# The carried-in decays loaded over two queues, thirteen warm-up products, and new orders of transfers and calls in a recurrent layer with experts and an MLP

**Trace summary.** The page is one execution under the profiler, slowest core; times in us unless marked ns, Lnnn a source line. Parts: engine busy times, 40 slices in busy tenths (PEclk is TensorE's granted clock), DMA queues, the critical chain, the costliest instruction groups (busy, mean ns, idle before and its releaser), DMA issues.

```text
span 88.5 us, 1549 instructions; the slowest of 8 cores (85.3 to 88.5 us)
## 1 busy us (share of the span) xinstructions
PE 83.2 (94%) x511; PEld 67.1 (76%) x511; DVE 53.6 (61%) x125; ACT 48.6 (55%) x115; POOL 41.6 (47%) x40
## 2 busy tenths in 40 slices
PE   3968999999999999999999999999999999999970
PEld 1316978898899989987689875998898887445960
DVE  2065070999999699999999996655912020030331
ACT  2313325949999999968915759878700041305210
POOL 0040500880096589456999999579602021400000
PEclk9999999999999999999999999999999999999999
DMA  0979999996079998999999999999997000000002
GB/s 15 298 142 246 298 324 377 313 294 251 19 222 254 276 233 293 300 207 225 185 364 430 348 308 312 318 343 321 359 333 307 4 0 11 0 0 0 0 0 59
DMA packets 4407, 19.01 MB, mean 215 GB/s; under 512 B 496, under 2 KB 1456, under 8 KB 3248
## 3 DMA queue, kind: packets, MB, share of 16 engines
q1 hardware_dynamic: 4016, 18.64, 69.5%
q10 hardware_dynamic: 384, 0.28, 1.0%
HBM read 18.75 MB, written 0.16 MB: 214 GB/s over the span
## 4 chain that ended last, share of the span: by engine, by line
PE 89%; DMA 4%; DVE 3%; POOL 1%; issue 1%; DVEq 0%
PE bank L1019 13%; PE bank L1009 8%; PE bank L1079 8%; PE bank L1119 8%; PE bank L1102 7%; PE bank L983 7%; PE bank L1057 4%; PE bank L1031 4%; PE bank L1047 4%; DMA x_sb<-in_x 4%; PE bank L975 4%; PE bank L1135 4%; PE bank L976 3%; PE bank L977 3%; PE bank L1067 2%; PE bank L1092 2%
## 5 line engine op out<-in xcount | busy, mean ns | idle before, releaser
L353 DVE SCALAR_TENSOR_TENSOR acc<-bank,pack_b,acc 128x255 f32<-128x255 f32 (+2 forms) x36 | 15.0, 473 | 3.1 <-ACT acc L647 2.3
L1019 PE MATMUL bank<-wgu_sb,xr 128*128 128x352 f32 x40 | 12.7, 459 | 0.0
L856 POOL TENSOR_TENSOR acc<-acc,last_tap 128x506 f32<-128x506 f32 x6 | 7.6, 1271 | 9.0 <-DVE acc L353 9.0
L865 POOL TENSOR_TENSOR wx_lo<-wx_sb,wx_hi 128x512 fp32r<-128x512 f32 x6 | 7.6, 1277 | 5.9 <-ACT wx_hi L721 5.9
L647 ACT ACTIVATE acc<-bank,pack_b 128x256 f32<-128x256 f32 x16 | 8.9, 571 | 2.2 <-PE bank L983 2.1
L871 POOL TENSOR_TENSOR m<-m,s_own 128x512 f32<-128x512 f32 x8 | 10.1, 1276 | 0.0
L1019 PEld LDWEIGHTS bank<-wgu_sb,xr 128*128 128x128 f32 x40 | 7.2, 190 | 3.2
L369 DVE TENSOR_TENSOR_SCAN m<-m,bank 128x512 f32<-128x512 f32 x8 | 9.4, 1204 | 0.0
L1009 PE MATMUL bank<-xrT,wz_sb 128*128 128x128 f32 x64 | 7.6, 275 | 0.0
L1009 PEld LDWEIGHTS bank<-xrT,wz_sb 128*128 128x128 f32 x64 | 7.4, 192 | 0.0
L975 PE MATMUL bank<-xrT_hi,wx_hi 128*128 128x256 f32 x24 | 7.4, 308 | 0.0
(11 more groups left out here) (130 smaller groups left out, 164.4 us busy)
## 6 DMA issues: line engine op xcount, KB each, us to landing
wgu_sb<-in_wgu SPq DMA_DIRECT2D x5, 704.0 KB, 11.2
wz_sb<-in_wz SPq DMA_DIRECT2D x2, 1024.0 KB, 14.0
m<-decay_rows SPq DMA_DIRECT2D x2, 1024.0 KB, 11.5
wo_sb<-in_wo SPq DMA_DIRECT2D x2, 1024.0 KB, 24.2
mi_sb<-in_mi SPq DMA_DIRECT2D x2, 1024.0 KB, 25.5
wd_sb<-in_wd SPq DMA_DIRECT2D x1, 1792.0 KB, 22.0
wx_sb<-in_wx SPq DMA_DIRECT2D x3, 512.0 KB, 10.0
cp<-decay_rows SPq DMA_DIRECT2D x2, 512.0 KB, 17.8
```

The source lines that it names most:

```text
L353: ins = dve.scalar_tensor_tensor(a, pb[:, jj * SEQ:jj * SEQ + SEQ - s], conv_w[:, tile, TAPS - 1 - s:TAPS - s], a, ALU.mult, ALU.add)
L1019: ins = pe.matmul(pb[:, 0:BLK], xnT[:, k, :], w[:, gu, k, :], start=(k == 0), stop=(k == KH - 1))
```

**Old kernel.**

| what | value |
|---|---|
| time, median of 3 runs | 90.26 us (89.92 to 90.69) |
| profiled execution, its own time | 90.31 us |
| its span, slowest core (core 3) | 88.5 us |
| spans of cores 0 to 7 | 87.5, 85.3, 85.5, 88.5, 88.0, 85.5, 86.3, 86.0 us |
| granted TensorE clock, cores | 0.996 to 1.000 |
| busy on core 3: TensorE, VectorE, ScalarE, GpSimd | 83.2, 53.6, 48.6, 41.6 us |
| bytes moved on core 3 | 19.01 MB, 215 GB/s over the span |

**Computes.**

```python
xn = layernorm(x)
# recurrent layer
r  = rmsnorm(xn, ln1_w)
z, xBC, dt = split(r @ in_proj_w.T, [2048, 2048 + 128, 32])
xBC = silu(causal_conv(xBC, taps=4) + conv_b)         # x: 32 heads of 64; B, C: 64 states each
dt  = softplus(dt + dt_bias)
h_t = exp(-exp(A_log) * dt_t) * h_(t-1) + dt_t * x_t * B_t        # over 256 tokens
y_t = h_t @ C_t + D * x_t
y   = rmsnorm(y * silu(z), mnorm_w) @ out_proj_w.T
x1  = xn + y
gate, up = split(rmsnorm(x1, ln2_w) @ mlp_in_w.T, 2)              # 1024 each
s   = x1 + (silu(gate) * up) @ mlp_out_w.T
# experts: 8 of width 176, the best 2 weighted, and one shared of width 352
w   = top2(sigmoid(xn @ gate_w.T)), normalised, times 2.5
e   = sum over experts of w * ((silu(xn @ wg.T) * (xn @ wu.T)) @ wd.T) + the shared one
out = x + s * silu(e)
```

**Change tried.** The constant tile is filled by GpSimd (128 columns) in place of VectorE (512 columns), the warm-up products read one column of it broadcast to 512, and thirteen of them stand before the transposes in place of ten. `cp` comes back half on SyncE's queue and half on ScalarE's, whose call waits for the stored decay rows as SyncE's does. The loads, and the calls of all four compute engines, stand in a new order, and `FILL_ORDER` is rewritten for it (left out here). The products, their sizes and the bytes moved stay the same, but for the warm-up.

```diff
-WARM = (10, 2)
+WARM = (13, 2)
...
             def load_carried():
+
                 sp.wait_ge(decays_out, 2 * 16)
-                for a in range(2):
-                    heads = slice(a * HEADS // 2, (a + 1) * HEADS // 2)
-                    sp.dma_start(cp[HD * a:HD * a + HD, :, :].rearrange("p j t -> p (j t)"),
-                                 decay_rows[1, heads, :].rearrange("h t -> (h t)").partition_broadcast(HD)).then_inc(carried_in, 16)
+                heads = slice(0, HEADS // 2)
+                sp.dma_start(cp[0:HD, :, :].rearrange("p j t -> p (j t)"),
+                             decay_rows[1, heads, :].rearrange("h t -> (h t)").partition_broadcast(HD)).then_inc(carried_in, 16)
...
-            load_gu(0)
+            load_gu(1)
             load_wz(0)
             load_wx(4)
+            load_gu(0)
+            load_gu(2)
+            load_decays(0)
             load_wz(1)
-            load_decays(0)
-            load_gu(1)
-            load_gu(2)
+            load_carried()
             load_decays(1)
-            load_carried()
             load_gu(3)
+            load_wo(0)
             load_gu(4)
-            load_wo(0)
             load_wo(1)
             load_wd()
             load_mi(0)
+            load_mo()
             load_mi(1)
-            load_mo()
             for half in range(2):
                 cols = slice(half * P, half * P + P)
                 reached(sp, "out_ready", half + 1)
@@ -409,7 +409,6 @@
                     gate(dve, q)
 
...
             corrected_log()
             finish_dt()
             log_decay()
...
-            sigmoid_sum()
             tap(1, 1)
+            tap(1, 2)
             sigmoid()
+            tap("bc", 1)
             best()
-            tap(1, 2)
             best_index()
+            tap("bc", 2)
             best_weight()
-            tap("bc", 1)
             tap(1, 3)
-            tap("bc", 2)
-            prefix_weight()
+            tap("bc", 3)
+            best_masks()
             tap(2, 1)
             tap(2, 2)
-            best_masks()
-            tap("bc", 3)
             both_masks()
-            weigh_x(0)
-            expert_weights()
             tap(3, 1)
             tap(3, 2)
+            expert_weights()
+            expert_hidden(1)
             tap(4, 1)
+            prefix_weight()
             tap(4, 2)
+            weigh_x(0)
+            tap(5, 1)
+            tap(5, 2)
+            expert_hidden(0)
             scan(0)
             scan(1)
+            expert_hidden(2)
             scan(2)
-            expert_hidden(0)
-            tap(5, 1)
-            tap(5, 2)
+            scan(3)
+            weigh_x(1)
+            scale_carried(0)
             tap(6, 1)
-            weigh_x(1)
             tap(6, 2)
-            scan(3)
+            tap(7, 1)
+            tap(7, 2)
+            scale_carried(1)
             scan(4)
-            tap(7, 1)
+            gated(0)
+            weigh_x(2)
             scan(5)
-            expert_hidden(1)
-            tap(7, 2)
-            scale_carried(0)
-            weigh_x(2)
-            scan(6)
-            scale_carried(1)
-            gated(0)
-            scan(7)
-            expert_hidden(2)
+            gated(1)
             scale_carried(2)
             weigh_x(3)
-            gated(1)
+            scan(6)
+            gated(2)
+            scale_carried(3)
+            scan(7)
             expert_hidden(4)
             expert_hidden(3)
-            gated(2)
-            scale_carried(3)
             gated(3)
             scale_last_out()
             variance_g()
             residual()
+            variance_1()
             place_x1()
-            variance_1()
             mlp_hidden(0)
             mlp_hidden(1)
             result(0)
...
+            def load_carried():
+                act.wait_ge(decays_out, 2 * 16)
+                heads = slice(HEADS // 2, HEADS)
+                act.dma_start(cp[HD:P, :, :].rearrange("p j t -> p (j t)"),
+                              decay_rows[1, heads, :].rearrange("h t -> (h t)").partition_broadcast(HD)).then_inc(carried_in, 16)
+
             def place_bc():
                 pb = await_full(act, "sb")
                 made(act.activation(s_own[:], pb[:, 0:P], ACT.Copy), "sb_ready")
@@ -789,62 +794,63 @@
             first_tap(0)
             high_part_wx(2)
             high_part_wx(3)
+            score_exp()
             first_tap(1)
+            decays()
             high_part_wx(4)
-            score_exp()
-            decays()
             first_tap("bc")
+            silu_conv(0)
             high_part_wx(5)
             first_tap(2)
-            silu_conv(0)
+            first_tap(3)
+            silu_conv("bc")
             silu_conv(1)
-            first_tap(3)
-            high_part_wx(7)
-            scale_x(0)
-            silu_conv("bc")
+            silu_z(1)
+            gate_silu(1)
+            high_part_wx(6)
             first_tap(4)
-            silu_conv(2)
-            high_part_wx(6)
             place_eye()
-            silu_z(0)
-            gate_silu(0)
-            silu_conv(3)
             place_bc()
             first_tap(5)
+            high_part_wx(7)
+            gate_silu(0)
+            silu_conv(2)
+            gate_silu(2)
+            silu_conv(3)
+            silu_conv(4)
+            load_carried()
+            scale_x(0)
+            silu_z(0)
+            first_tap(6)
+            first_tap(7)
+            silu_conv(5)
             silu_z(2)
-            first_tap(6)
-            silu_conv(4)
-            silu_z(1)
-            silu_z(3)
-            gate_silu(2)
-            first_tap(7)
             scale_x(1)
-            gate_silu(1)
-            silu_conv(5)
-            scale_x(2)
             hidden_t(0)
             silu_conv(6)
+            scale_x(2)
             silu_conv(7)
+            hidden_t(1)
+            square(0)
             gate_silu(3)
-            square(0)
+            silu_z(3)
+            scale_out(0)
+            scale_out(1)
+            square(1)
+            square(2)
             scale_x(3)
             gate_silu(4)
-            scale_out(0)
-            square(1)
-            scale_out(1)
-            square(2)
             scale_out(2)
+            hidden_t(2)
             square(3)
-            hidden_t(1)
-            hidden_t(2)
             place_x1()
             square_x1()
+            mlp_silu(0)
+            mlp_hidden_t(1)
             hidden_t(3)
             silu_experts()
-            mlp_silu(0)
-            mlp_hidden_t(1)
+            mlp_silu(1)
             mlp_hidden_t(0)
-            mlp_silu(1)
             mlp_hidden_t(2)
             mlp_hidden_t(3)
 
@@ -883,6 +889,9 @@
                     reached(pool, "gsq_summed", q - 1)
                 made(pool.tensor_tensor(gsq[:, 0, :], gsq[:, 0, :], gsq[:, q, :], ALU.add), "gsq_summed")
 
+            def fill_warm():
+                made(pool.memset(warm[:, 0:P], 1.0), "warm_ready")
+
             def rstd():
                 reached(pool, "power_ready")
                 for n, cols in enumerate((slice(0, 2), slice(2, 3))):
@@ -904,36 +913,37 @@
                 reached(pool, "xg_step")
                 made(pool.tensor_tensor(xg[:], xg[:], x_sb[:, OWN, :], ALU.add), "xg_step")
...
+            fill_warm()
             rstd()
             low_xr()
             low_part_wx(2)
             low_part_wx(3)
             low_part_wx(4)
+            low_part_wx(5)
             add_last_tap(2)
-            low_part_wx(5)
+            low_part_wx(6)
+            add_last_tap(3)
             low_part_wx(7)
-            add_last_tap(3)
-            low_part_wx(6)
             add_last_tap(4)
+            add_last_tap(5)
             weigh_decays(0)
             weigh_decays(1)
-            add_last_tap(5)
-            add_last_tap(6)
             weigh_decays(2)
             weigh_decays(3)
+            add_dx(0)
+            add_last_tap(6)
+            add_last_tap(7)
+            add_dx(1)
             weigh_decays(4)
+            gate(pool, 0)
             weigh_decays(5)
-            add_last_tap(7)
-            add_dx(0)
-            weigh_decays(6)
-            gate(pool, 0)
-            weigh_decays(7)
-            add_dx(1)
             add_dx(2)
             gate(pool, 1)
             gate(pool, 2)
+            weigh_decays(6)
+            add_squares(1)
+            weigh_decays(7)
             add_dx(3)
-            add_squares(1)
             add_squares(2)
             rstd_of_g()
             rstd_of_1()
...
                 for _ in range(n):
-                    pe.matmul(bank[7][:, :], warm[:, 0:P], warm[:], start=True, stop=True)
+                    pe.matmul(bank[7][:, :], warm[:, 0:P], warm[:, 0:1].to_broadcast([P, 512]), start=True, stop=True)
 
             reached(pe, "warm_ready")
             open_clock_gate(WARM[0])
@@ -1155,57 +1165,57 @@
             project_dt()
             project_x(0)
             project_x(1)
+            route()
             project_x("bc")
```

(63 more changed lines are left out.)

**After the run.** New time over old: 1.0935, so slower.

| | before | after |
|---|---|---|
| time, median | 90.09 us (4 runs) | 98.16 us (4 runs, 97.50 to 98.63) |
| ratio after to before | 1 | 1.0935, 95% interval 1.0808 to 1.1061 |
| spans of cores 0 to 7 (us) | 87.5, 85.3, 85.5, 88.5, 88.0, 85.5, 86.3, 86.0 | 96.4, 90.9, 92.0, 94.4, 91.0, 95.9, 92.3, 94.3 |
| mean granted clock | 0.996 to 1.000 | 0.960 to 0.981 |

The change makes the kernel 9% slower, and every core's span is longer, by 3.0 to 10.4 us.

What follows compares the result with a forecast made beforehand. TensorE was taken to bound the kernel; removing slow products (88.5 - 3.5 = 85.0) and waits (88.0 - 2.5 = 85.5) left 85.5 + 1.0 new waits + 1.8 above the span = 88.3 us, range 86.9 to 90.3 us.

Steps and rivals of the forecast that it cites:

- The slow early products of core 3 go: Core 3's unsplit x projections start 1.88 us earlier and take 1.63 us less, bridged by thirteen warm-up products: 3.5 us saved.
- The waits of core 4 go: TensorE on core 4 no longer waits 1.7 us for VectorE's up-bank read and 0.8 us for x's SiLU: 2.5 us.
- the 85.5 us of the forecast: Predicted span of core 4 without its waits, 88.0 - 2.5 us, before new waits and time above the span.
- About 1 us given back for new waits: Allowance for VectorE's tight packing, wz's second half behind the decay store, and expert products interleaved with transposes at the MLP's end.
- The strongest way to the other side: Decay rows land later behind 384 KB more weight loads; scans and taps hold TensorE some 3 us more, about 91.3 us.

**Why the prediction was wrong.**

The forecast was 88.3 us (86.9 to 90.3), and faster with a chance of 0.68. The kernel takes 98.16 us against 90.09. The main cause is one transfer: ScalarE's half of the carried-in decays (`cp`) is issued at 33 to 34 us, because its call stands behind the SiLU of unit 4 in ScalarE's list, and lands at 43 to 48 us, while on core 0 VectorE wants it at 39.5 us and TensorE wants the bank behind it at 42.2 us. With that one call moved to 23 us the kernel took 91.2 us: 7.0 of the 8 us come back.

- **The slow early products of core 3 go (3.5 us).** In the changed kernel the x projections begin at 8.2 to 8.9 us on all eight cores and none is slow. The warm-up part alone, put in the kernel before, measured a ratio of 0.996 (0.987 to 1.005): the term added nothing to the time that can be measured, and other cores are nearly as late. The prediction put the slow products down to the gap behind ten warm-up products. The gap alone does not make them: core 4 stood 1.5 us there, core 3 1.0 us, and core 4's x projections were not slow. Slow warm-up products alone do not either: the ten took 4.45 us on core 3 and on cores 0, 1, 5 and 7 (3.74 us on core 4), and those four stood 0.6 us or less and had no slow x projections. Only core 3 had both. The granted clock recorded for its early stretches is 1.00, over the slow products too, so it does not settle the cause. With thirteen products none of 48 cores in six profiled executions had slow x projections, with ten one of 16 in two; whether thirteen prevent them stays open.
- **The waits of core 4 go (1.7 us for an up bank, 0.8 us for x's SiLU).** They are gone after the change on every core. Cores that met hardly a new wait, in the runs with an earlier issue of that half, reach 85.2 to 85.9 us, around the 85.5 us of the forecast.
- **About 1 us given back for new waits.** This is the step that failed. VectorE's packing and `wz` were named in it (the `wz` wait is real, 3.1 us on the worst core with the call moved ahead), but the carried-in decays, whose transfer the change splits over two queues, had no term at all. The wait they cause is 3.1 to 7.0 us on TensorE, and the slow products after it cost 2.6 us more on core 0 (granted clock 0.53).
- **The strongest way to the other side.** It named the stored decay rows landing later behind 384 KB of weights, at 91.3 us. They did not: SyncE's first load of the own half's decays (`m`) was issued at 22.7 to 23.6 us after the change and at 22.6 to 24.2 us before, landed at 28.5 to 31.2 us after and at 27.1 to 32.5 us before, and VectorE never waited for it after. The time ended on that side, and beyond the 91.3 us, by another way.

The trace of before had the warning. There the two halves of `cp` were issued at 25 to 28 us and took 13 to 19 us to land, so the second landed at 41.6 to 46.1 us (45.7 us on core 3), and VectorE first used them at 42.9 to 46.3 us: 2 us of slack at most. The new order of VectorE's calls wants them at 38.4 to 39.5 us (as the trace after shows), and the half on ScalarE's queue is issued 5 to 8 us later than before. Even with the landing of before, VectorE would have stood up to 46.1 - 39.5 = 6.6 us, and TensorE, which wants the bank at 42.2 us, up to 3.9 us (estimates from these rows). With both halves on SyncE's queue, so without the later issue, TensorE stood 3.8 us on the worst core.

Two nearby reasons fall. VectorE's other work standing behind the wait is not it: with the scaling put behind four more taps the kernel took 97.8 and 98.0 us, no better. And it is not the second queue as such. Issued early on ScalarE's queue the half landed 10.5 us after its issue on the slowest core; with both halves on SyncE's queue the second took up to 18.6 us and the kernel 93.4 us. The Trainium skill (DMA: Bandwidth & Descriptors, "Queues, rings and completion order") says that each DMA engine takes turns between the queues for which it has work. This case agrees in part: from 39 to 42 us on core 0 ScalarE's queue had 37% of the engines' time, SyncE's 60%, but from 33.9 to 39 us, after the issue, none of ScalarE's packets moved on that core, while on cores 1, 2 and 5 some moved between 36 and 39 us, and no run here shows why.

What stays open is the last 1.6% over the kernel before. With the call moved ahead, TensorE still stands up to 3.1 us for `wz`'s second half, which the change put behind the wait for the stored decay rows. It is not the only thing in the way: on the slowest core SyncE's half of `cp`, next in that queue, landed at 43.3 us, and VectorE stood 3.4 us for it. Putting `wz`'s half ahead again, with the call moved too, made `m` land at 41.5 us on the worst core and the kernel took 96.9 us, so that place is no better; other orders and another split were not tried.

**What to carry to other kernels.**

When orders of calls are rewritten, check each transfer on its own: when it can be issued in the new list of the engine that issues it, how long such a transfer took to land in the trace, and when its first reader now comes. A DMA call in a compute engine's list is issued when the work ahead of it is done, so put it right behind what it waits for. In a kernel that keeps TensorE full, price a stall with the slow products that follow it (here 7.0 us of stall and 2.6 us behind it).

**What the runs showed of the hardware.**

With ScalarE's call moved ahead, the two halves of `cp`, 512 KB each and issued within 1 us of each other, landed 10.5 us (ScalarE's queue, otherwise empty) and 19.1 us (SyncE's queue, with 2 MB issued just ahead) after issue: a second queue let a transfer pass the first one's backlog. In the order of before, with one half of `cp` issued on ScalarE's queue at 30.5 us, the second half of `m` took 19.4 us on a core where it had taken 15.3 us, and ScalarE's queue had 19% of the DMA engines' time. And in the changed kernel TensorE's granted clock, 0.88 over the 7.2 us with almost no products, was 0.53 in the next 5.4 us, with busy products throughout, before it came back to 1.00.
